# Adjacency and tokens in long runs, and the first key placement behind the last loads, in a graph and attention kernel on eight cores

### What is the reference?

```python
neighbor_node_features = adj @ node_features            # node_features = xn
neighbor_edge_features = jnp.einsum('ij,ji->i', adj, adj)[:, None]
support = jnp.concatenate((xn, neighbor_node_features, neighbor_edge_features), axis=1)
x = x + support @ weight + bias
# then: layernorm, per-head features sx, q (4 experts), k, v, causal softmax attention, gate, small ffn
k = jnp.einsum('bnsd,nod->bnso', sx, wk)
```

### Which lines change?

The host lays out the tokens as (partition, tile, feature) and each adjacency block as (partition, tile, column). A partition's part of a block transfer is then one run of 8 KB in memory instead of four of 2 KB, and its part of a token transfer one run of 2 KB instead of four of 512 B. The strips (`adj_rows`) stay as they were. In the order of arrivals the placement of group 0's keys (the fill and the twelve copies) moves from ahead of block (3,3) to behind the strips of (3,3).

```diff
-            ("strips", (1, 3)), ("block", (2, 3)), ("strips", (2, 2)), ("strips", (2, 3)), ("keys", 0), ("block", (3, 3)),
-            ("strips", (3, 3))])
+            ("strips", (1, 3)), ("block", (2, 3)), ("strips", (2, 2)), ("strips", (2, 3)), ("block", (3, 3)),
+            ("strips", (3, 3)), ("keys", 0)])
...
-            x_v = a["x_tokens"].rearrange("(i p) d -> p i d", p=P)
+            x_v = a["x_tokens"]
...
-            adj_v = a["adj_turned"].rearrange("(i p) j -> p i j", p=P)
...
                     r, c = which
-                    rows = slice(GT * r, GT * r + GT)
-                    sp.dma_start(adj[:, c, rows, :], adj_v[:, rows, group_cols(c)]).then_inc(block_in[r, c], 16)
+                    sp.dma_start(adj[:, c, GT * r:GT * r + GT, :], a["adj_blocks"][r, c]).then_inc(block_in[r, c], 16)
...
-        in_maps.append({"x_tokens": np.ascontiguousarray(arrays["x"][order]),
-                        "adj_turned": np.ascontiguousarray(arrays["adj"].T[order][:, order]),
+        tokens = arrays["x"][order].reshape(NT, P, H).transpose(1, 0, 2)
+        turned = arrays["adj"].T[order][:, order].reshape(NG, GT, P, NG, GW).transpose(0, 3, 2, 1, 4)
+        in_maps.append({"x_tokens": np.ascontiguousarray(tokens), "adj_blocks": np.ascontiguousarray(turned),
```

### What did one profiled run look like?

How to read it: one execution, slowest core, us unless ns; L and a number is a source line. 1 busy time by engine, 2 the same in 40 slices (tenths; PEclk the granted TensorE clock), 3 DMA queues, 4 the chain that set the end, 5 groups by cost and what they waited for, 6 DMA issues and landing times. The chain is left out here.

```text
span 289.3 us, 4015 instructions; the slowest of 8 cores (277.8 to 289.3 us)
## 1 busy us (share of the span) xinstructions
PE 215.5 (74%) x1461; PEld 119.5 (41%) x1461; DVE 161.6 (56%) x389; ACT 75.9 (26%) x146; POOL 94.8 (33%) x82
## 2 busy tenths in 40 slices
PE   0499999403996787798876995999999999893132
PEld 0344444101442332463544464545545555572111
DVE  2930333384836896349467383376686682366543
ACT  2211100000020010432422323623533535550322
POOL 5000236295275635003000000544455466861000
PEclk9999999955999598559976577699999999997555
DMA  6999979949899394891130000320000000000000
GB/s 162 285 328 284 314 203 260 291 126 260 240 366 307 92 213 124 275 191 27 45 78 8 18 0 8 101 66 3 2 0 3 2 0 3 2 3 0 1 2 18
DMA packets 22756, 34.09 MB, mean 118 GB/s; under 512 B 2096, under 2 KB 9392, under 8 KB 22736
## 3 DMA queue, kind: packets, MB, share of 16 engines
q1 hardware_dynamic: 22736, 33.83, 41.5%
HBM read 28.37 MB, written 0.39 MB: 99 GB/s over the span
## 5 line engine op out<-in xcount | busy, mean ns | idle before, releaser
L398 POOL TENSOR_TENSOR col_sums<-col_sums,edge_prod 128x512 f32<-128x512 f32 (+3 forms) x36 | 44.9, 1247 | 85.8 <-DVE edge_parts L455 82.7
L661 PE MATMUL acc<-adj,y 128*128 128x512 f32 x128 | 64.3, 641 | 0.0
L455 DVE CUSTOM_DVE_ANT_0 edge_prod<-edge_prod,adj 128x512 f32<-128x512 f32 (+3 forms) x40 | 37.7, 981 | 38.4 <-DMA edge_prod<-adj_rows 38.3
L1238 POOL TENSOR_TENSOR pair_probs<-probs 128x1024 f32<-128x1024 f32 (+7 forms) x32 | 45.4, 1418 | 38.0 <-PE sums L1116 25.1
L1167 ACT ACTIVATE probs<-scores 128x1024 f32<-128x1024 f32 (+7 forms) x64 | 36.7, 622 | 44.3 <-PE scores L1094 44.3
L1183 DVE TENSOR_REDUCE chunk_max<-chunk 128x1 f32<-128x512 f32 (+1 forms) x54 | 33.9, 640 | 19.8 <-PE chunk L197 19.5
L661 PEld LDWEIGHTS acc<-adj,y 128*128 128x128 f32 x128 | 25.7, 208 | 28.9 <-issue 28.1
L1094 PE MATMUL scores<-queries,keys 128*128 128x512 f32 (+9 forms) x96 | 27.1, 377 | 0.0
L1106 PE MATMUL outT<-probs,v_all 128*32 128x256 f32 (+15 forms) x512 | 24.0, 289 | 1.6 <-ACT probs L1167 1.6
L197 PE MATMUL chunk<-keys,blocks 128*128 128x512 f32 (+1 forms) x54 | 23.9, 450 | 0.0
L666 PE MATMUL acc<-col_sums,pack 128*128 128x512 f32 x8 | 7.2, 996 | 21.7 <-POOL col_sums L398 21.7
(11 more groups left out here) (160 smaller groups left out, 268.8 us busy)
## 6 DMA issues: line engine op xcount, KB each, us to landing
adj<-adj_turned SPq DMA_DIRECT2D x16, 1024.0 KB, 11.9
edge_prod<-adj_rows SPq DMA_DIRECT2D x28, 256.0 KB, 7.2
keys<-hi_k SPq DMA_DIRECT2D x30, 64.0 KB, 2.0
x<-x_tokens SPq DMA_DIRECT2D x4, 256.0 KB, 6.3
keys<-fills SPq DMA_DIRECT2D x1, 1024.0 KB, 9.4
keys<-lo_k SPq DMA_DIRECT2D x15, 64.0 KB, 2.0
edge_prod<-adj_rows SPq DMA_DIRECT2D x4, 192.0 KB, 7.5
pack<-weights SPq DMA_DIRECT2D x1, 622.0 KB, 12.4
```

The lines of the kernel that those rows point to most:

```text
L398: pool.tensor_tensor(col_sums[:, own], col_sums[:, own], edge_prod[:, u % STRIP_RING, skip:n], ALU.add).then_inc(cols_added, 1)
L455: dve.tensor_tensor_reduce(out=strip, in0=strip, in1=adj[:, h, j, cols], scale=1.0, scalar=0.0, op0=ALU.mult, op1=ALU.add, accum_out=edge_ ...
L661: pe.matmul(acc[g][:], y[:, c, :], adj[:, g, c, :], start=False, stop=False)
L1238: pool.tensor_tensor(pair_probs[:, pair % 2, :, 0:n], probs[:, u % PROB_RING, :, 0:n], probs[:, (u + 1) % PROB_RING, :, 0:n], ALU.add).the ...
```

### How fast was the old version?

| | |
|---|---|
| measured, 2 runs | 290.02 us (289.62 to 290.41) |
| profiled execution | 291.08 us |
| span of its slowest core (core 4) | 289.3 us; the others 277.8 to 288.1 us |
| TensorE matmul busy | 215.5 us (74%) |
| VectorE, ScalarE, GpSimd busy | 161.6, 75.9, 94.8 us |
| packets of the main DMA queue | 22736, 33.83 MB, 41.5% of 16 engines' span |
| 16 block loads | 1024.0 KB each, median 11.9 us from issue to landing |
| 4 token loads | 256.0 KB each, median 6.3 us |
| first key fill, first 12 key copies | issued between 101.03 and 114.72 us |

### Did it help?

The edit cost 1.9% of the run time.

The changed kernel took 297.01 us (median of 11 runs, 294.25 to 298.50) against 290.66 us (10 runs, 289.02 to 293.01): ratio 1.019, 95% interval 1.0146 to 1.0235. It is slower by 6.4 us by the medians.

What follows compares the result with a forecast made beforehand. TensorE was taken to wait for column sums of groups 0 and 1, their strips queued behind blocks in a crowded DMA queue. Sum: -8 + 9.6 = +1.6 us, about 1 us back: 290.6 us, range 284.5 to 296.5.

Steps and rivals of the forecast that it cites:

- The cost of the placement: Group 0's key placement waits behind the strips of (3,3) for ring buffers, so group 1's high keys come 9.6 us later.
- an emptier queue: When the twelve key copies are issued later, the DMA queue is less full, giving about 1 us back.
- without any gain from the long runs: Case in which the long runs of blocks and tokens bring nothing: the time is 297 us or more.
- The gain of the earlier sums: Group 1's column sums, and all up to strips (2,3), come about 8 us earlier through long runs of blocks and tokens.
- The better rate that it aimed at: Full stretches of the DMA queue, at 321 and 352 GB/s before, should come nearer to 352 GB/s.
- 9 blocks ahead of the strips that end group 0's sum: In the load queue, 9.4 MB of blocks take 27 us at 345 GB/s instead of 31 at 300, about 4 us.
- the delay passed on whole: ScalarE and TensorE work in order behind group 1's high keys, so the full 9.6 us delay reaches the end.
- The shares of tokens and blocks in the gain: At the loads: 2 us from the tokens, about 4 us from the 9 blocks before group 0's sum, later blocks up to 8.

### Why the prediction had the kind of the cost right and the time too low

**Main cause.** The moved placement of group 0's keys made the kernel slower: with the long runs kept and the placement put back ahead of block (3,3) it took 285.67 us against 297.01, and with the placement alone moved 298.36 against 290.72. The cost is a wait on the issuing engine. The four strips of (3,3) go into a ring of five buffers and are held until GpSimd has added earlier strips; everything behind them in the same order waits too. On core 4 their issue took SyncE 10.61 us, and the high part of group 1's keys was written 29.2 us after the copy of group 1's bank instead of 17.9. With the placement behind block (3,3) but ahead of the strips the kernel took 287.36 us: 9.7 us of the 11.3 came back. The Trainium skill says, in DMA: Bandwidth & Descriptors, section Anatomy of one DMA — SWDGE (gpsimd) path, that DMA engines do not wait on semaphores and that such a wait happens on the issuing sequencer before dispatch; the trace agrees, as the fill went out only at 104.16 us, behind the 10.61 us of the strips.

The forecast was 290.6 us in a range of 284.5 to 296.5. The measured median of 297.01 us lies just above it; the ratio of 1.019, put on the 290.02 us known at the time, gives 295.5 us, inside it.

**The cost of the placement: right in kind, 2.5 us short.** The prediction had followed the ring to GpSimd's add of the third strip of (2,3), put the delay at 9.6 us (its own times, 126 and 116.2 us, give 9.8) and took 1 us off for an emptier queue. Measured between the bank's copy and the keys it was 11.1 us (29.0 against 17.9, means of eight cores). The 1 us did not come: the fill and the copies were issued over 13.8 us (104.16 to 117.97) against 13.7 before. Of the rest, on core 4, 0.6 us lies between the add and the fill (103.6 to 104.16), which the sum had left out, and 0.6 us in the add itself, which came 13.3 us after the bank's copy (90.31 to 103.6) instead of 12.7 (98.30 to 110.95). Its remark that without any gain from the long runs the time is 297 us or more fits the 298.36 us of the placement alone.

**The gain of the earlier sums: mis-sized, and this is the step that failed.** The prediction let the sums come 8 us earlier, from token loads 2 us quicker and blocks at 345 instead of 300 GB/s. Over the eight cores the copy of group 1's bank moved only from 94.6 to 90.7 us, 3.9 us, and the rate from 10 to 50 us only from 293 to 318 GB/s. The better rate that it aimed at, 352 GB/s, had been reached on one core with the short runs, so it was no sign of what long runs bring. (It also counted 9 blocks ahead of the strips that end group 0's sum; the order of arrivals has 10.) So the sum for the mean of the cores is -3.9 + 11.1 = +7.2 us, against the predicted -8 + 9.6 - 1 = +0.6; the mean span rose by 6.6 us and the medians by 6.4. In every kernel of this case the mean core needed 169.7 to 171.4 us from the writing of these keys to its end, so the delay passed on whole, as the prediction had said.

The slowest core alone would have hidden this, by luck. In the profiled executions core 4 moved its copy from 98.30 to 90.31 us, the 8 us that were forecast; but at 98.30 it had been the latest of the eight, and core 2 moved only from 91.90 to 90.75. Its span stayed, 289.3 and 289.2 us, though its keys were written 3.3 us later (116.22 and 119.47): from there to the high part of group 3's keys it took 51.6 us before and 47.9 after, at granted clocks of 0.70 and 0.77. The change does not give this: from the keys to the end the mean core took 171.1 us before and 170.5 after.

**The shares of tokens and blocks in the gain: wrong way round.** The prediction gave the tokens 2 us, from a quicker start, and the blocks the rest. TensorE in fact started later after the change (11.1 against 9.8 us, means). It did so with the long token runs alone too (10.8) and not with the long block runs alone (10.1), so it goes with the tokens' runs; why is not shown. Ahead of group 0's column sums its stop on core 4 shrank from 15.26 to 4.32 us all the same. Yet the long token runs alone gave a ratio of 0.9867 (286.98 us) and the long block runs alone 1.003 (290.97 us); both together 0.9843 (285.67 us). What moved was the arrival of the first strips, which start the chain of edge products: the first product began at 33.4 us before, 33.9 with the blocks alone, 31.1 with the tokens alone, 29.2 with both. Where it began late, the next strips waited longer for their buffers and the DMA engines had less to do: from 30 to 40 us the mean DMA share was 0.90 before and 0.79 with the blocks alone, but 0.99 with the tokens alone and 0.98 with both.

Why 1 MB of tokens in short runs holds back strips that land 20 us later is not settled. SyncE's issue of the six first blocks took 14.5 us before, 11.9 with long tokens alone, 8.2 with long blocks alone and 4.0 with both (means of the cores). Long tokens shorten it in either case, which fits; but long blocks alone shorten it by 6.3 us and the first product did not come earlier. By the Trainium skill, DMA: Bandwidth & Descriptors, section Why small descriptors are slow (HBM only), each packet bears a fixed overhead of about 3 cycles beside its 32-byte beats, which is an estimated 16% of the cycles of a 512 B packet, 4.5% at 2 KB and 1% at 8 KB. The runs agree that the 512 B runs are worth removing, but not in the size: 1 MB at the 300 GB/s of a full queue is 3.5 us, of which that estimate would save some 0.4 us, while the tokens' runs moved group 1's bank by 2.6 us (94.6 to 92.0).

### What carries over to other kernels?

A load or copy that shares an issuing engine with loads that wait for ring buffers inherits their waits; before moving it behind them, find the release of the last of them in the trace of the consumer, here GpSimd, and price the distance. A gain read on the slowest core of one execution is not the gain of the metric: read the same term on every core (here 8.0 us on that core and 3.9 on the mean), since the others may have no such slack and one of them becomes the slowest. Small loads at the head of the queue can deserve the long runs first: here 1 MB of tokens alone brought 1.3%, and for 16 MB of blocks alone no gain is shown.

### What did the runs show of the hardware?

A third of the packets gone (22736 to 15056) left the share of the 16 DMA engines nearly as it was (41.5% to 40.7% of the span). Blocks of 8 KB per partition did not land sooner after their issue than four runs of 2 KB (12.2 against 11.9 us, which holds their wait in the queue). The rate of the busy queue did rise: over 10 to 50 us, at a mean DMA share of 0.99 to 1.00, the mean core moved 304 GB/s with the blocks in short runs and the tokens in long ones, and 318 to 322 GB/s with both in long runs.

The issuing engine pays for short runs as well: six block loads of 1 MB behind the tokens held SyncE for 14.5 us with four runs of 2 KB per partition and for 8.2 us with one run of 8 KB (means of the cores, tokens in short runs).

Which core is the slowest is decided in part by TensorE's clock. From the high part of group 1's keys to that of group 3's, core 5 of the changed kernel took 52.8 us (122.44 to 175.21) and core 4 took 47.9 (119.47 to 167.33), at the same work. The stretch on core 5, then on core 4, then on core 4 of the kernel before (the last three columns are clock, DMA share, GB/s):

```profile
122.44:175.21 52.77, 43.97 (x152) 26.55 (x153) 30.16 (x76) 16.33 (x33) 2.43 (x3) 0.66 0.25 55
119.47:167.33 47.86, 38.34 (x152) 23.33 (x152) 29.06 (x75) 16.33 (x33) 2.43 (x3) 0.77 0.28 61
116.22:167.83 51.61, 42.47 (x152) 25.33 (x153) 30.10 (x76) 16.34 (x33) 2.43 (x3) 0.70 0.36 90
```

TensorE was busy for 43.97 us at a granted clock of 0.66 and for 38.34 us at 0.77, with 152 instructions on each: means between the two levels, 2.4 GHz and half of it, of which core 5 spent more time at the lower one. Both had come out of the long stop for the keys at the lower level (0.50 in the 10 us from 120 us); why core 5 stayed there longer is not shown.
